# New engine orders and PSUM banks, a split output transfer, weight rounding moved between engines, and fillers in blocks of 128 columns

### What is the reference?

```python
x = pad(x)[:, ::2]                       # 16 batches, 750 rows kept as 384, 192 wide, fp32
p = softmax(xs @ xs.T / sqrt(192))       # within segments of 64 kept rows
h = p @ xs
y = layernorm(h)
q, k, v = y @ Wq.T + bq, y @ Wk.T + bk, y @ Wv.T + bv      # 12 heads of 16
q, k = softmax(q, over the head's 16), softmax(k, over the rows)
h = h + (q @ (k.T @ v / sqrt(16))) @ Wp.T + bp
logits = layernorm(h) @ weights_in.T     # 21 nodes
h = h + sum over a path of 11 nodes of gelu(logit) * weights_out[node]
# each step goes to node 2i+1 or 2i+2 by the sign of the logit
```

### Which lines change?

The banks and the orders on all engines are set anew. Output of batch 0 goes in two transfers instead of one, four in all. keep_warm counts in blocks of 128 columns, at most four in one matmul, and its places and amounts differ; three stand near the end. VectorE's copy of the second weights is now the repeated half (rows 64 to 127) and stands earlier; ScalarE rounds the first half. On ScalarE and GpSimd the columns of the keys come after those of the queries and values. ScalarE and VectorE swap tiles of the first normalisation; VectorE takes the third path steps and one scaling of queries, GpSimd the first steps and one normalisation of queries. The rest of the diff is further moves of calls within each engine's list.

```diff
-        S_BANK = (3, 6)
-        SEG_PT_BANK = (4, 5)
-        H_BANKS = ((4, 1, 7), (1, 3, 4))
-        ROUTER_BANK, WP_ROUTER_BANK = 7, 7
-        YT_BANKS = ((2, 5, 6), (4, 5, 7))
-        K_BANKS = ((2, 0), (7, 2))
-        K_TOK_BANKS = ((5, 5), (4, 2))
-        QV_BANKS = ((3, 1, 6), (3, 4, 0))
-        KV_BANK = (6, 7)
-        MIX_BANK = (6, 4)
-        Q_CH_BANKS = ((7, 3), (7, 3))
-        OUT_BANKS = ((6, 0, 2), (7, 5, 1))
-        COEF_BANKS = ((2, 2), (1, 6))
-        FFN_BANKS = ((6, 3, 0), (7, 4, 5))
+        S_BANK = (5, 0)
+        SEG_PT_BANK = (4, 3)
+        H_BANKS = ((1, 6, 2), (0, 1, 6))
+        ROUTER_BANK, WP_ROUTER_BANK = 6, 4
+        YT_BANKS = ((2, 5, 7), (1, 7, 0))
+        K_BANKS = ((5, 6), (7, 5))
+        K_TOK_BANKS = ((3, 6), (7, 5))
+        QV_BANKS = ((0, 2, 3), (4, 1, 2))
+        KV_BANK = (0, 0)
+        MIX_BANK = (6, 2)
+        Q_CH_BANKS = ((4, 1), (0, 6))
+        OUT_BANKS = ((4, 3, 4), (5, 0, 1))
+        COEF_BANKS = ((6, 1), (3, 1))
+        FFN_BANKS = ((7, 0, 2), (5, 4, 6))
...
+            sp.wait_ge(result_done_vector, 2)
+            sp.dma_start(out[:, 0, 0:NT - 1, :], result[0][:, 0:NT - 1, :]).then_inc(stored, 16)
+            sp.wait_ge(result_done_vector, 3)
+            sp.dma_start(out[:, 0, NT - 1, :], result[0][:, NT - 1, :]).then_inc(stored, 16)
             sp.wait_ge(result_done, 1)
-            sp.wait_ge(result_done_vector, 2)
-            sp.dma_start(out[:, 0, :, :], result[0][:, :, :]).then_inc(stored, 16)
-            sp.wait_ge(result_done, 2)
-            sp.wait_ge(result_done_vector, 3)
+            sp.wait_ge(result_done_vector, 4)
             sp.dma_start(out[:, 1, 0:NT - 1, :], result[1][:, 0:NT - 1, :]).then_inc(stored, 16)
-            sp.wait_ge(result_done_vector, 4)
+            sp.wait_ge(result_done_vector, 5)
             sp.dma_start(out[:, 1, NT - 1, :], result[1][:, NT - 1, :]).then_inc(stored, 16)
-            sp.wait_ge(stored, 16 * 3)
...
+            fill_mask()
+            pool.wait_ge(mask_filled, 1)
+            cut_mask_below()
             pool.wait_ge(rest_high_done, 1)
-            low_second_weights(K_COLUMNS)
-            pool.wait_ge(rest_high_done, 2)
             low_second_weights(QV_COLUMNS)
+            pool.wait_ge(mask_cut, 1)
+            cut_mask_above()
             pool.wait_ge(var1_done, 4)
             first_deviations(1, 0)
             pool.wait_ge(var1_done, 5)
             first_deviations(1, 1)
+            pool.wait_ge(rest_high_done, 2)
+            low_second_weights(K_COLUMNS)
...
             exponentials(0)
             act.wait_ge(router_transposed, 1)
             copy_router()
+            act.wait_ge(seg_rz_done, 1)
+            tokens(0, 0)
+            act.wait_ge(s_shifted, 2)
+            exponentials(1)
+            act.wait_ge(seg_rz_done, 3)
+            tokens(0, 2)
             act.wait_ge(w_a_loaded, 16)
             round_first_weights(QV_COLUMNS)
-            act.wait_ge(s_shifted, 2)
-            exponentials(1)
-            act.wait_ge(seg_rz_done, 2)
-            tokens(0, 1)
-            act.wait_ge(seg_rz_done, 3)
-            tokens(0, 2)
-            round_first_weights(K_COLUMNS)
             act.wait_ge(seg_pt_done, 2)
             blocks(1)
             act.wait_ge(w_b_loaded, 16)
+            round_second_weights(K_COLUMNS)
+            round_second_weights(QV_COLUMNS)
             act.wait_ge(rest_loaded, 16)
-            round_rest(K_COLUMNS)
-            repeat_second_weights(QV_COLUMNS)
             round_rest(QV_COLUMNS)
             act.wait_ge(seg_rz_done, 4)
             tokens(1, 0)
             act.wait_ge(yt_done, 1)
+            round_first(0, 0)
             round_second(0, 0)
-            round_first(0, 0)
             act.wait_ge(seg_rz_done, 5)
             tokens(1, 1)
...
-            def round_second_weights(columns):
-                nc.vector.tensor_copy(w_hi[0:B0, 1, columns], rest_raw[0:B0, columns])
+                nc.vector.tensor_tensor(w_lo[:, 0, columns], w_raw[:, 0, columns], w_hi[:, 0, columns].bitcast(F32), ALU.subtract).then_inc(w_low_a_done, 1)
+            def repeat_second_weights(columns):
...
+            def queries_by_channel(b, g):
+                nc.vector.tensor_scalar(q_ch[b][0:CH, g, :], q_ch_ps(b, g), k_rsum[b][:, g:g + 1], None, ALU.mult)
...
+            def third_steps(b):
+                nc.vector.tensor_tensor(pairs(paths[b], 2, 6), pairs(paths[b], 2, 6), twice(paths[b][:, :, 0:2]), ALU.mult).then_inc(steps_taken3, 1)
...
-            fill_ones(0)
             clear_warm()
-            fill_ones(1)
             mark_rows()
             query_ones(1)
+            fill_ones(0)
+            clear_blocks(0)
+            fill_ones(1)
+            clear_blocks(1)
+            query_ones(0)
             clear_rest()
-            query_ones(0)
-            clear_blocks(1)
-            clear_blocks(0)
             dve.wait_ge(s_done, 3)
...
+            dve.wait_ge(h_done, 1)
+            segment_sums(0, 0)
             dve.wait_ge(s_max_done, 2)
             shift_scores(1)
-            dve.wait_ge(h_done, 1)
-            segment_sums(0, 0)
             dve.wait_ge(h_done, 2)
             segment_sums(0, 1)
-            dve.wait_ge(seg_rz_done, 1)
-            tokens(0, 0)
             dve.wait_ge(h_done, 3)
             segment_sums(0, 2)
+            dve.wait_ge(seg_rz_done, 2)
+            tokens(0, 1)
+            dve.wait_ge(h_copied, 1)
+            first_statistics(0, 0)
             dve.wait_ge(h_copied_vector, 1)
-            first_statistics(0, 0)
-            dve.wait_ge(h_copied, 1)
             first_statistics(0, 1)
             dve.wait_ge(stats1_done, 1)
             first_moments(0, 0)
...
             first_moments(0, 2)
             dve.wait_ge(moments1_done, 2)
             first_variances(0, 1)
+            dve.wait_ge(w_high_a_done, 1)
             low_first_weights(QV_COLUMNS)
             dve.wait_ge(moments1_done, 3)
             first_variances(0, 2)
             dve.wait_ge(rstd1_done, 1)
             normalise(0, 0)
-            dve.wait_ge(w_high_a_done, 2)
-            low_first_weights(K_COLUMNS)
+            dve.wait_ge(w_b_loaded, 16)
+            repeat_second_weights(QV_COLUMNS)
             dve.wait_ge(h_done, 4)
             segment_sums(1, 0)
             dve.wait_ge(rstd1_done, 2)
             normalise(0, 1)
+            dve.wait_ge(rstd1_done, 3)
+            normalise(0, 2)
             dve.wait_ge(h_done, 5)
             segment_sums(1, 1)
-            dve.wait_ge(rstd1_done, 3)
-            normalise(0, 2)
-            dve.wait_ge(w_b_loaded, 16)
-            round_second_weights(QV_COLUMNS)
...
-            def keep_warm(free_bank, steps):
+            def keep_warm(free_bank, blocks):
                 still = warm[:, :].bitcast(mybir.dt.bfloat16)
-                for _ in range(steps):
-                    nc.tensor.matmul(bank(free_bank)[:, 0:4 * P].rearrange("p (r c) -> p r c", c=P), still,
-                                     still.unsqueeze(1).to_broadcast([P, 4, P]), start=True, stop=True)
+                for first in range(0, blocks, 4):
+                    n = min(4, blocks - first)
+                    nc.tensor.matmul(bank(free_bank)[:, 0:n * P].rearrange("p (r c) -> p r c", c=P), still,
+                                     still.unsqueeze(1).to_broadcast([P, n, P]), start=True, stop=True)
             pe.wait_ge(warm_built, 1)
-            keep_warm(7, 6)
+            keep_warm(7, 14)
             pe.wait_ge(x_ch_first_loaded, 16)
             scores(0, 0)
-            keep_warm(7, 4)
+            keep_warm(7, 2)
             pe.wait_ge(x_ch_loaded[0], 16)
             scores(0, 1)
             scores(0, 2)
-            keep_warm(7, 6)
+            keep_warm(7, 25)
             pe.wait_ge(seg_exp_done, 1)
             pe.wait_ge(ident_built, 1)
             transpose_exponentials(0)
+            keep_warm(7, 2)
             pe.wait_ge(x_ch_loaded[1], 16)
             scores(1, 0)
+            pe.wait_ge(w_in_centred, 1)
+            transpose_router()
             scores(1, 1)
             scores(1, 2)
-            pe.wait_ge(w_in_centred, 1)
-            transpose_router()
             pe.wait_ge(seg_pt_copied_vector, 1)
             pe.wait_ge(x_tok_loaded[0], 16)
             pe.wait_ge(ones_built, 1)
             segment_values(0, 0)
+            pe.wait_ge(router_ready, 1)
             segment_values(0, 1)
-            pe.wait_ge(router_ready, 1)
             segment_values(0, 2)
-            keep_warm(5, 1)
+            keep_warm(7, 12)
             pe.wait_ge(seg_exp_done, 2)
             transpose_exponentials(1)
-            keep_warm(6, 4)
+            keep_warm(7, 23)
             pe.wait_ge(seg_pt_copied, 1)
             pe.wait_ge(x_tok_loaded[1], 16)
             segment_values(1, 0)
...
             transpose_tile(0, 2)
             segment_values(1, 2)
             pe.wait_ge(yt_low_a_done, 1)
-            pe.wait_ge(h_copied, 4)
```

(173 more changed lines are left out.)

139 lines of the change are left out of this document (60 added, 79 removed).

### Where does the old version spend its time?

How to read it: one execution, slowest core, us unless ns; L and a number is a source line. 1 busy time by engine, 2 the same in 40 slices (tenths; PEclk the granted TensorE clock), 3 DMA queues, 4 the chain that set the end, 5 groups by cost and what they waited for, 6 DMA issues and landing times.

```text
span 48.1 us, 1091 instructions; the slowest of 8 cores (46.9 to 48.1 us)
## 1 busy us (share of the span) xinstructions
PE 40.1 (83%) x267; PEld 30.5 (63%) x267; DVE 36.0 (75%) x144; ACT 23.9 (50%) x69; POOL 12.8 (27%) x37
## 2 busy tenths in 40 slices
PE   0499999799489946999999999999999999888300
PEld 0233454278227727789997999999986999547100
DVE  0878006576799999999999998797998899961700
ACT  1900000302999993826869419899617222366200
POOL 1681000000029952144000055000000786830000
PEclk9999999999999999999999999999999999999996
DMA  0197699996000000000000000000000000000093
GB/s 0 37 227 63 176 292 297 211 254 132 26 7 7 0 14 0 0 0 0 7 0 0 0 0 0 0 0 0 14 0 0 7 0 0 7 0 0 0 365 125
DMA packets 2298, 2.73 MB, mean 57 GB/s; under 512 B 226, under 2 KB 1778, under 8 KB 2292
## 3 DMA queue, kind: packets, MB, share of 16 engines
q1 hardware_dynamic: 2260, 2.64, 21.6%
q0 software_dynamic: 32, 0.02, 1.0%
HBM read 2.07 MB, written 0.59 MB: 55 GB/s over the span
## 4 chain that ended last, share of the span: by engine, by line
PE 73%; issue 9%; DVE 7%; ACT 3%; DVEq 0%; ACTq 0%
PE psum L1021 11%; PE psum L1008 10%; PE psum L983 8%; PE psum L988 8%; PE psum L954 5%; PE psum L997 4%; PE psum L979 4%; PE psum L970 4%; PE psum L1013 3%; PE psum L1000 3%; PE psum L1003 3%; PE psum L1017 2%; DVE result L696 2%; PE psum L992 2%; PE psum L958 2%
## 5 line engine op out<-in xcount | busy, mean ns | idle before, releaser
L1021 PE MATMUL psum<-warm 128*128 128x512 bf16 x21 | 7.2, 483 | 1.8 <-DVE warm L583 1.8
L343 POOL TENSOR_TENSOR rstd<-var,minus_half 128x1 f32<-128x1 f32 x6 | 3.4, 577 | 13.9 <-DVE var L624 13.9
L1008 PE MATMUL psum<-mix,q_ch 97*128 97x224 f32 (+1 forms) x24 | 5.2, 356 | 0.1
L1021 PEld LDWEIGHTS psum<-warm 128*128 128x128 bf16 x21 | 2.2, 114 | 4.4 <-issue 3.5
L350 POOL TENSOR_TENSOR rstd<-var,minus_half 128x2 f32<-128x2 f32 (+1 forms) x4 | 2.5, 638 | 8.0 <-DVE var L675 8.0
L1008 PEld LDWEIGHTS psum<-mix,q_ch 97*128 97x128 f32 (+1 forms) x24 | 4.3, 190 | 0.4 <-issue 0.4
L983 PE MATMUL psum<-w_hi,yt 128*128 128x416 f32 x12 | 4.0, 372 | 0.0
L436 ACT ACTIVATE seg_p<-seg_p 128x192 f32<-128x192 f32 x2 | 0.7, 355 | 6.1 <-DVE seg_p L609 6.1
L988 PE MATMUL psum<-yt,w_hi 128*96 128x384 f32 x12 | 3.6, 352 | 0.1
L983 PE MATMUL psum<-w_lo,yt 128*128 128x416 f32 x9 | 3.2, 351 | 0.0
L979 PE MATMUL psum<-w_hi,yt 128*128 128x416 f32 x6 | 2.3, 378 | 1.0 <-DVE yt L630 1.0
(11 more groups left out here) (121 smaller groups left out, 107.9 us busy)
## 6 DMA issues: line engine op xcount, KB each, us to landing
x_tok<-x_tok_dram SPq DMA_DIRECT2D x2, 288.0 KB, 7.7
w_raw<-w_first_dram SPq DMA_DIRECT2D x1, 304.0 KB, 8.8
x_ch<-x_ch_dram SPq DMA_DIRECT2D x1, 288.0 KB, 7.5
out<-result SPq DMA_DIRECT2D x1, 288.0 KB, 2.5
x_ch<-x_ch_dram SPq DMA_DIRECT2D x1, 192.0 KB, 2.6
out<-result SPq DMA_DIRECT2D x1, 192.0 KB, 2.2
wp_ext<-wp_t_dram SPq DMA_DIRECT2D x1, 168.0 KB, 6.7
rest_raw<-w_second_dram SPq DMA_DIRECT2D x1, 152.0 KB, 8.6
```

Of the source, the lines that this page charges most:

```text
L343: nc.gpsimd.tensor_tensor(rstd1[b][:, t:t + 1], var1[b][:, t:t + 1], minus_half[:, t:t + 1], ALU.pow).then_inc(rstd1_done, 1)
L1008: last = nc.tensor.matmul(out_ps(b, t), q_ch[b][0:k, g, t * P:(t + 1) * P], mix[b][0:k, g, :], start=(g == 0), stop=(g == 1))
L1021: nc.tensor.matmul(bank(free_bank)[:, 0:4 * P].rearrange("p (r c) -> p r c", c=P), still, still.unsqueeze(1).to_broadcast([P, 4, P]), star ...
```

### How fast was the old version?

| What | Value |
|---|---|
| time, median of 3 (lowest to highest) | 49.64 us (49.56 to 49.86) |
| the profiled execution: its time, its span | 49.66 us, 48.1 us |
| spans of the eight cores | 46.9 to 48.1 us |
| busy of the span: PE, PEld, DVE, ACT, POOL | 83%, 63%, 75%, 50%, 27% |
| the chain that ended last, by engine | PE 73%, issue 9%, DVE 7%, ACT 3% |
| fillers (L1021) in all | 21, 7.2 us |
| DMA engines' busy share, 4 to 12 us | 0.88 to 0.91 |
| last output transfer issued | 45.84 us, lands 2.0 us after issue |

### Faster or slower?

Slower: a run takes 2.7% more time than it did.

The changed kernel takes 51.04 us (median; 50.88 to 52.04) against 49.6 us before: a ratio of 1.027, 95% interval 1.022 to 1.032. The profiled execution took 50.9 us with a span of 49.3 us, against 49.66 us and 48.1 us before. Ranges here hold disturbed executions too; ratios leave them out.

The account below looks back on a forecast made before the run. Loads and the two elementwise engines were taken to set the pace until 18.40 us, then TensorE, if VectorE keeps pace. The sum was 49.64 - 0.97 + 0.22, or 48.9 us, range 48.1 to 49.9.

Parts of the forecast that it names:

- the gain of 0.97 us before the first query product: Gap before 18.40 us: TensorE's whole wait vanishes, 0.65 us from VectorE's cast, 0.32 us from earlier rounding for the queries.
- the end of TensorE's list: After the last coefficients: the last transfer still follows the last copy; no time was added or taken off.
- The strongest way to the other side: TensorE waits for VectorE, 0.3 us each, and a filler block overruns its gap: 50.3 us; slower by over 1%: chance 0.13.
- The early load as the bound: Before the first scores: second batch's channel load lands at about 9.5 us, so fewer fillers bring nothing and batch 0's gains become waiting.
- Giving back in the middle: The 23 us after the first query/value product: VectorE can spare only an estimated 0.75 us, so 0.22 us is given back.
- The split of the output brings nothing: At the end: splitting the first output gains nothing, since the last transfer still follows the last copy.

### Why was the prediction wrong?

The forecast was 48.9 us (48.1 to 49.9); measured were 51.04 us against 49.6 us before. Two steps failed: the gain of 0.97 us before the first query product, which a new stall ate, and the end of TensorE's list, which was priced at nothing. The strongest way to the other side that it named (engines waiting for VectorE, a filler block past its gap, 50.3 us) had the right sign, and parts of it are in the traces: one wait of 0.32 us, and late fillers that cost 0.36 us.

**The two main causes.** From the first product with x_tok to the end of the span the cores took 36.67 to 37.21 us before and 38.08 to 38.24 us after, about 1.2 us more.

- GpSimd's subtraction of the second weights stands beside two of VectorE's normalisations. With this subtraction alone moved to VectorE, every core took 37.33 to 37.41 us, about 0.8 us less than the changed kernel.
- The end of TensorE's list is longer. With this end alone put into the kernel before, seven of its cores took 37.38 to 37.54 us, about 0.5 us more than before.

Together that is the loss, within 0.1 us. They were not undone together, so it is an estimate from these stretches that the kernel would then be about as fast as before.

**The gain before the first query product: the step that failed by the most.** The prediction took 0.65 us from VectorE's cast no longer standing beside GpSimd's subtraction, and 0.32 us from rounding for the queries that comes earlier. The cast did fall, from 1.23 to 0.37 us. But the subtraction met the next VectorE instructions, and two normalisations took 1.67 us. TensorE waited 0.88 us for them, where before it had waited 0.97 us for the cast's chain. From the first product with x_tok to the first query product the changed kernel takes 7.29 us on every core; on seven of the eight cores of before it was 7.08 to 7.26 us, on the slowest 7.51 us. With the subtraction on VectorE the two normalisations took 0.65 us and this stretch 6.78 us. So a gain was there, 0.3 to 0.7 us, and the stall took it away. By the Trainium skill, SBUF — State Buffer, "Who interferes with whom", a cast or tensor_scalar in a two-port mode and a GpSimd operation shut each other out for a whole instruction; the trace agrees as far as the stall goes, 1.67 us beside the subtraction and 0.65 us without it.

**The end of TensorE's list, which the prediction priced at nothing.** It looked only at the last transfers there. From the first transposed coefficients to the last result each core took 4.06 to 4.14 us before and 5.43 us after. About 0.9 us of these 1.37 us come back behind the last result (from 2.66 to 3.11 us down to 1.94 to 2.10 us). With the new end alone in the kernel before, the time went from 49.74 to 50.9 us. But about 0.6 us of that is the clock: in the profiled execution the end took 6.02 us instead of 5.43 us on the latest core, since the granted clock fell to 0.50 (1.2 GHz) at about 45.7 us, before TensorE was through; on the changed kernel's latest core the clock held. The 1.37 us (5.43 less 4.06) split up by what each run left:

- Without the three late fillers: 5.07 us, so they cost 0.36 us. They run past the moment at which their data are there.
- With the leaf products (coefficients times weights_out, one for each tile) of neighbouring tiles back to back again and the last residual in the gap: 4.62 us, another 0.45 us. Two leaf products on different 32 rows of the array take 0.59 us together, one by itself takes 0.59 us too. The change put a transpose between two of them, and fillers and transposes between the others. By the Trainium skill, TensorE: Matmul & The Clock Gate, Part 3, small matmuls on different groups of rows run at the same time in the array; the trace agrees, with 0.59 us for x2 and for x4.
- With ScalarE's last gelu ahead of a copy again: 4.37 us, another 0.25 us. The remaining 0.31 us were not isolated. GpSimd's last power ends 1.56 us after the first transposed coefficients start, before it was 1.27 us, which would fit. These parts hold in this order only: with the new end of TensorE's list in the kernel before, ScalarE's and GpSimd's orders as they were, the stretch was 5.43 us too.

**The early load as the bound: wrong for seven of the eight cores.** The prediction let the second x_ch load, at 9.5 us, absorb all changes in the fillers. That landing time was core 0's; on the other cores of before the load took 4.2 to 5.3 us and their scores began 1.4 us or more after it. On core 6 of the changed kernel it landed after 4.4 us, at 6.4 us, and its scores began at 9.43 us. In between TensorE worked through seven fillers in 2.85 us, 0.43 us for each of 512 columns, at 1.2 GHz, though the exponentials were ready at 7.3 us. (The granted clock reads 1.00 there; the level is read from 512 columns in 0.43 us.) With the old early fillers the fillers behind the scores took 1.47 us, and the first query products lay 1.3 us apart instead of 2.1 us. On the slowest core this is worth only 0.1 to 0.2 us in the profiled runs.

**Giving back in the middle: too small, and for another reason.** Predicted were 0.22 us for a full VectorE; the stage from the first query product to the first transposed coefficients grew by 0.53 us on the slowest core. With the subtraction on VectorE it shrank by 0.27 us, and the wait of 0.32 us for VectorE's copy of mix was gone, although VectorE then had one subtraction more to do. What is left of this growth, 0.26 us on the slowest core, wasn't isolated. It also limits the gain: even without the stall the first transposed coefficients started 29.93 us after the first product with x_tok, against 29.96 us on seven cores of before and 30.40 us on the slowest, so that of the forecast 0.75 us (0.97 less 0.22) at most 0.47 us was to be had.

**"The split of the output brings nothing": right for the changed kernel.** The time from the last result to the end of the span is 1.94 to 2.10 us with its four transfers, and 1.98 to 2.15 us in the kernel before with the new end and its three. With a dense end it might help: in the changed kernel with the first fillers and the end of the lists put back seven cores took 2.38 to 2.70 us, against 2.66 to 3.11 us before, but there the stretch up to the last result was also 0.31 us longer, so this wasn't isolated.

The sum for the slowest core: +0.11 to the first query product, +0.53 in the middle, +1.29 at the end, -0.73 behind the last result, together +1.20 us, that is 48.1 to 49.3 us.

### What carries over to other kernels?

Before moving work away from a contended instruction, look which instruction will then stand beside the same partner: here the cast was freed, and two normalisations were caught. Price the last few microseconds of each engine's list as carefully as the largest gap, and net of what the transfers behind them give back: 14 blocks of fillers and a few moved calls made that stretch 1.37 us longer, of which about 0.5 us stayed in the span. Products that use different row groups belong next to each other. Where cores start at different moments, compare stretches that begin at the same instruction, core by core, before comparing medians.

### What did the runs show of the hardware?

- The granted clock can fall before the end and make a longer end cost more than its own length: in the profiled executions of four kernels it fell to 0.50 (1.2 GHz) between about 44 and 46 us on one or two cores while TensorE still had leaf products to do. In the microsecond in which the reading began to fall TensorE was busy for 0.42 to 1.00 of it, and a filler stood right ahead in one kernel only. A pair of leaf instructions then took 1.00 instead of 0.59 us, and eight of them 1.83 instead of 1.24 us. In the kernel before it fell on two cores between 44 and 45 us as well, when TensorE was done or nearly so, and their ends stayed at 4.06 us. What sets that moment was not isolated.
- A program's time is that of its latest core, and the start differs by core. On the changed kernel TensorE waited up to 1.07 us for the load of x_ch ahead of its second scores on some cores and not at all on others, and the same seven fillers took 2.18 us on one core and 2.85 us on four. Among the kernels with the sparse early fillers, first query products began between 16.43 and 20.43 us in the profiled executions, among all with the old amounts between 16.88 and 18.61 us. That is probably why three of the runs did not show in their medians what their cores show in a stage.
